# Attention on one core: V's first piece ahead of the two remaining score pairs of a step

## The edit

In `values_between` the call that multiplies the first 128 query columns of V's product moves from behind the first half of the second score pair and `score_high` to ahead of them. The two pairs (first half with `score_high`, `score_low` with second half) then stand one behind the other, and the remaining 384 columns follow as before. No instruction is added or removed, and the waits move with the calls that hold them; `scores(..., 1, ..., (0,))` and `values` from column 0 on wait for the same second exponent instruction.

```diff
             def values_between(q, kv, p, kt, s, u, score):
 
+                values(p, kt, s, u, slice(0, P))
                 scores(q, kv, p, kt + 1, s + 1, 1, None, (0,))
                 score_high(*score)
-                values(p, kt, s, u, slice(0, P))
                 score_low(*score)
                 scores(q, kv, p, kt + 1, s + 1, 1, None, (1,))
                 values(p, kt, s, u, slice(P, HALF))
```

## What the kernel has to compute

```python
xn = _layernorm(x)
# attention (Q and K turned by their positions, K and V repeated over the heads)
scores  = jnp.einsum('bhqd,bhkd->bhqk', Qr, Kr) / HEAD_DIM ** 0.5
weights = jax.nn.softmax(scores, axis=-1)
out     = jnp.einsum('bhqk,bhkd->bhqd', weights, V_rep)
attn    = out.transpose(0, 2, 1, 3).reshape(b, s, d) @ W_o
x = x + attn + ffn(xn)
```

## The kernel as it stood

| | before |
|---|---|
| time, median of 3 (lowest to highest) | 511.3 us (511.15 to 511.53) |
| profiled execution: its own time, its span | 511.25 us, 509.3 us |
| TensorE (PE) busy, granted clock | 499.2 us (98%), 1.00 |
| ScalarE (ACT) busy | 409.5 us (80%) |
| VectorE (DVE) busy | 368.7 us (72%) |
| exponents, L778, 128x1024 | x256, 1024 ns each |
| gain, L729, 128x512 | x128, 597 ns each |
| maximum after `score_high`, L983 | x128, 681 ns each |
| V, L1343 (all widths) | x1584, 151.3 us |

### Its profile

The page is one execution under the profiler, slowest core; times in us unless marked ns, Lnnn a source line. Parts: engine busy times, 40 slices in busy tenths (PEclk is TensorE's granted clock), DMA queues, the critical chain, the costliest instruction groups (busy, mean ns, idle before and its releaser), DMA issues.

```text
span 509.3 us, 10897 instructions
## 1 busy us (share of the span) xinstructions
PE 499.2 (98%) x3904; PEld 275.6 (54%) x3904; DVE 368.7 (72%) x868; ACT 409.5 (80%) x551; POOL 172.3 (34%) x214
## 2 busy tenths in 40 slices
PE   8999999999999999999999999999999999999997
PEld 8836999888888544344444443434334443344433
DVE  4684867977867578888788778888887888873113
ACT  2646776666566699999999999999999999997672
POOL 5007777543530004042742335423444226300000
PEclk9999999999999999999999999999999999999999
DMA  8992467755562132132222034024123212001101
GB/s 289 370 297 68 122 200 233 218 157 149 158 178 68 57 87 61 42 86 85 62 69 80 24 85 125 23 60 112 41 63 96 75 42 72 15 3 33 42 31 63
DMA packets 41428, 52.76 MB, mean 104 GB/s; under 512 B 9792, under 2 KB 27584, under 8 KB 41376
## 3 DMA queue, kind: packets, MB, share of 16 engines
q1 hardware_dynamic: 29152, 34.36, 22.7%
q0 software_dynamic: 3408, 9.31, 7.1%
q10 hardware_dynamic: 8816, 8.40, 4.9%
HBM read 36.18 MB, written 15.60 MB: 102 GB/s over the span
## 4 chain that ended last, share of the span: by engine, by line
PE 94%; ACT 3%; DVE 2%; DMA 1%; issue 0%; ACTq 0%
PE bank L1343 27%; PE bank L1273 14%; PE bank L1333 11%; PE bank L1212 9%; PE bank L1229 9%; PE bank L1283 7%; PE bank L1388 3%; PE bank L1329 3%; PE bank L1173 3%; PE bank L1265 2%; PE bank L1251 2%; ACT xn_t L729 2%; PE bank L1162 1%; PE bank L1222 1%; DMA xs<-in_L_attn_x 1%; PE bank L1177 1%
## 5 line engine op out<-in xcount | busy, mean ns | idle before, releaser
L778 ACT ACTIVATE big<-bank 128x1024 f32<-128x1024 f32 x256 | 249.4, 1024 | 12.1 <-PE bank L1333 11.0
L1343 PE MATMUL bank<-big,v_st 128*32 128x128 f32 (+2 forms) x1584 | 151.3, 454 | 0.0
L1333 PE MATMUL bank<-qs,kb 64*128 64x512 f32 x512 | 130.6, 419 | 0.7 <-ACT big L778 0.7
L978 DVE TENSOR_REDUCE mx<-bank 128x1 f32<-128x512 f32 x128 | 87.8, 686 | 39.6 <-PE bank L1214 38.9
L729 ACT ACTIVATE xn_t<-bank 128x512 f32<-128x512 f32 x128 | 76.5, 597 | 25.9 <-PE bank L1251 14.4
L983 DVE TENSOR_REDUCE mx<-bank 128x1 f32<-128x512 f32 x128 | 87.2, 681 | 13.8 <-PE bank L1229 11.9
L989 DVE CUSTOM_DVE_ANT_0 xn_t<-bank,xn_t 128x512 f32<-128x512 f32 x128 | 87.9, 687 | 1.2
L1333 PEld LDWEIGHTS bank<-qs,kb 64*128 64x128 f32 x512 | 62.6, 184 | 28.6 <-ACT big L778 22.0
L1273 PE MATMUL bank<-xn,work 128*128 128x128 f32 x624 | 76.0, 275 | 0.0
L1273 PEld LDWEIGHTS bank<-xn,work 128*128 128x128 f32 x624 | 72.9, 192 | 0.6 <-issue 0.5
L642 POOL TENSOR_TENSOR xn<-xn,rden 128x256 f32<-128x256 f32 x15 | 9.5, 636 | 165.5 <-DVE rden L1070 149.8
(11 more groups left out here) (147 smaller groups left out, 554.2 us busy)
## 6 DMA issues: line engine op xcount, KB each, us to landing
qs<-q_hl SPq DMA_DIRECT2D x64, 128.0 KB, 2.8
rows_out<-xn ACTq DMA_DIRECT2D x37, 128.0 KB, 2.5
ka<-k_hl SPq DMA_DIRECT2D x64, 64.0 KB
kb<-k_hl SPq DMA_DIRECT2D x64, 64.0 KB, 2.2
xs<-in_L_attn_x SPq DMA_DIRECT2D x4, 512.0 KB, 6.4
big<-in_L_ffn_Wg SPq DMA_DIRECT2D x16, 128.0 KB, 6.4
big<-in_L_ffn_Wu SPq DMA_DIRECT2D x16, 128.0 KB, 6.5
big<-in_L_ffn_Wd SPq DMA_DIRECT2D x16, 128.0 KB, 6.4
```

Of the source, the lines that this page charges most:

```text
L778: act.activation(probs[kt % 2][:, 2 * j:2 * j + 2, :].rearrange("p r q -> p (r q)"), st_ps[j][:, :], ACT.Exp, scale=1.0 / math.sqrt(HD)).t ...
L978: nc.vector.reduce_max(mx[h][:, STEPS + k, 0:1], max_bank(v, i), axis=X_AXIS).then_inc(mx_taken, 1)
L1333: last = mm(out[i], kb[p][half[i], kt // QT, keys], qs[q][half[i], j, :], start=False, stop=True, skip_group_check=kt % QT > 0)
L1343: last = mm(o_ps[32 * r:32 * (r + 1), columns], v_st[p][:, key_block(kt), :], probs[kt % 2][:, r, columns], start=(kt == 0 and columns.sta ...
```

## A guess before measuring

The prediction took TensorE and ScalarE, about 2.5 us of work each per step, and their waits to bound a step. Two waits saved, 2.3 and 1.7 us, together 4.0, counted as 2.8, gave 508.5 us, range 506.0 to 511.7.

## Measured

Run time went down by 1.0%.

The changed kernel takes 506.26 us (median of 4, 505.83 to 506.56) against 511.24 us before: a ratio of 0.990 (95% interval 0.9887 to 0.9912), 5.0 us faster. The profiled execution took 506.56 us, with a span of 504.5 us.

The account below looks back on a forecast made before the run.

Parts of the forecast that it names:

- The same blocks reordered cost the same: TensorE, ordinary step: reordered blocks need 0.92 us against 0.98; as many switches between scores and V, their cost not saved.
- Step 1's wait: In step 1 of a unit `score_high` waits 0.2 us for VectorE's third maximum; removing this saves 2.3 us in all.
- The wait for the second exponents: Second score pair's wait passes to V's first piece; 0.06 us vanishes in about half of 56 ordinary steps, 1.7 us.
- The discount from 4.0 to 2.8 us for a full ScalarE: ScalarE's two exponents and gain already fill about 2.5 us of a step, so 2.8 us is counted of 4.0.
- The way to a slower kernel: `score_high`'s later maximum delays the next step's first pair, 0.06 us in each of 70 steps: 515.5 us; slower: chance 0.17.

## Afterwards

### Why the prediction was right, and where its sizes were off

In a step of the old order TensorE runs `score_first`, the first score pair, the first half of the second pair with `score_high`, V's first 128 columns, `score_low` with the second half, and V's other 384 columns; the new order has V's first piece ahead of both later pairs. `score_high` needs VectorE's third maximum of the step before; the second score pair and V need ScalarE's second exponents. Eight steps (0 to 7) make a unit, and the change acts in steps 1, 2, 4, 5 and 6 of 14 units, the ordinary steps.

**Main cause.** The kernel became 5.0 us faster (511.24 to 506.26 us) because two waits of TensorE no longer hold it up, and not because the order of blocks costs less. The larger is in step 1 of a unit: `score_high` waited there for VectorE's third maximum of step 0, which stands behind three small instructions that finish work of the former unit; now V's first piece runs in that time. Step 1 fell from 2.78 to 2.47 us in 13 units, 4.0 us. Moving that maximum ahead of the three on VectorE, with TensorE's old order, brought step 1 to 2.46 us and the kernel from 511.57 to 508.25 us; adding the changed order to that gave 506.15 us, no more than the change alone. The smaller is the wait of the second score pair for the second exponents, 0.09 us in step 5 and, once step 1 is short, in step 2 as well. V's first piece has that wait now, and it stands 0.33 us behind the first pair in any case, where the second pair stood 0.24.

**The forecast of 508.5 us: the right direction and the right two waits, with a gain too small.** The kernel gained 5.0 us where 2.8 were forecast, and 506.26 us lies only 0.26 us above the lower end of the range.

**The same blocks reordered cost the same: right, but two terms were off and cancelled.** The prediction summed the starts from first pair to last pair, where nothing waits, to 0.92 us for either order. In the new order that stretch takes 1.02 us, since the two pairs behind V stand 0.34 us apart on average and not the 0.24 taken from the old order. V's second piece, which the sum leaves out, then follows the last pair by 0.33 us instead of 0.43, so that both orders come to 1.35 from the first pair to V's second piece. That this cancels is luck as far as the sum goes. The result holds: with the third maximum taken early on VectorE and the second exponents 0.11 us shorter, which leaves neither wait, old and new order took 505.91 us both.

**Step 1's wait, forecast at 2.3 us: right in kind, too small.** This is the term of the sum that was mis-sized: it measured 4.0 us. The prediction took the 0.2 us of idle time that the list of waits shows for the weight load, and a total from a stretch with 12 of the 13 units. The step lost 0.31: 0.20 until `score_high` could start, and some 0.10 more where its weight load, which runs beside the matmul ahead when nothing holds it up, started only with its own matmul, so that V followed 0.42 us later instead of 0.33. The change moves `score_high` from 0.24 to 0.68 us behind the first pair, 0.44 later and not the "over half a microsecond" of the prediction, but more than the 0.20 that it needed. The length of the step, and unit 0 with 2.46 us beside the others' 2.78, stood in the trace of before.

The Trainium skill's page "TensorE: Matmul & The Clock Gate" (section "Architectural detail: the array is 16× 32×32, not 1× 128×128") says that TensorE's queue can pull weight loads ahead of running matmuls. The traces agree: with the maximum taken early the load of `score_high` came 0.17 us ahead of its matmul (338.64 and 338.81), beside the first pair that started at 338.57; behind the wait, in the kernel before, both came at 361.06.

**The wait for the second exponents, forecast at 1.7 us: about the right size, in other steps.** The prediction counted 0.06 us in about half of the 56 ordinary steps other than step 1, from a list that shows the wait 52 times. Of these, 38 lie in steps 4, 5 and 6, none in step 2, and the others outside the ordinary steps. The wait cost something in step 5 (14 x 0.09 = 1.2 us), where it let the second pair's load start only with its matmul, a little in step 6, and nothing in step 4, where the loads still ran ahead and the matmuls kept their pace. In step 2 it lay hidden behind the lateness of step 1: unit 0, whose step 1 was not late, had a step 2 of 2.55 us in the trace of before. With step 1's wait removed alone, step 2 rose from 2.47 to 2.55 us, 1.1 us; the change removes that too, and so is worth more than step 1's repair by itself (3.3 us).

**The discount from 4.0 to 2.8 us for a full ScalarE: wrong.** The prediction held back 1.2 us because ScalarE's exponents and its copy of a bank (the gain) fill about 2.5 us of a step. They were no floor above what the change reached: ordinary steps settled at 2.46 to 2.49 us, and with ScalarE's work 0.11 us shorter they stayed there, so ScalarE does not set that length. Without the discount the forecast would have been 507.3 us; with step 1 sized by the step's length, 13 x 0.31 + 1.7 = 5.7, it would have been 505.6 us.

**The way to a slower kernel: did not come.** The prediction feared that `score_high`'s later maximum would hold up the next step's first pair (`score_first`) by 0.06 us. Both do come later, and in the trace after the change VectorE's idle time moved to just before that maximum (waits for `score_high` of 20.3 us, 0.9 before). But in one such step 1 the maximum ran from 338.89 to 339.58 us, and the pair started at 339.80, 0.79 us behind V's second piece (0.78 in a step before). There were 0.2 us to spare, in 64 of the 70 ordinary steps. In the other six, all step 6, it was 0.05, and the pair came at most 0.04 us later than elsewhere; two units had that before as well.

### What to carry to other kernels

Where an engine's queue meets waits of several engines in one stretch, put in front the block whose wait is met by the time its turn comes, so that the later signals arrive while it runs; that pays only in the steps in which a wait lengthens the step, so measure the lengths of steps, by their place in the loop, before counting waits. A wait just ahead of a matmul can cost more than its own length, since the weight load no longer runs ahead (here 0.20 us of wait and 0.10 more). Removing one wait makes the next one count (1.1 of 4.0 us came back in step 2), and a wait on TensorE may be cheaper to remove at the other engine, here by moving one maximum ahead of three small instructions.

### What the runs showed of the hardware

Where the weight load of a 64-row score matmul starts with it, V's next piece stands some 0.10 us further behind than where the load runs ahead. In the 70 ordinary steps of the kernel before, `score_high` and `score_low` have V 0.39 to 0.44 us behind them in all 101 cases in which their load came at most 0.04 us ahead, and 0.31 to 0.34 in the 39 in which it came 0.09 us or more ahead. A wait for a semaphore brings that about (the load and the matmul of `score_high` both at 361.06 us in the kernel before, V 0.42 us later). So does V's first piece ahead of the pair: `score_low` and its load both start at 361.84 us in that step, and in the new order `score_high` and its load at 338.33, while the load of the pair after it (338.49) runs 0.19 us ahead. Each order has one such pair per step behind V's first piece, which goes with their equal cost; what holds the load back there is not shown.

Switching between score pairs and V's pieces cost about the same in either order: with no wait, pair to V 0.32 to 0.33 us on average and V's 128 columns to a pair 0.36. The two pairs in a row behind V stand 0.34 us apart, the first pairs of the old order 0.24; V's second piece then follows 0.33 us behind the last pair instead of 0.43, so that the sum is equal.
